# Two VectorE operands moved to PSUM: the bucket counts as seven scans, and the left comparisons

## The chip, the core and the metric

The kernel runs on one core of a Trainium2 chip. The time is the device time of one execution in microseconds (us); the median of three runs is compared. The core has TensorE (PE in the rows; PEld is its weight load), VectorE (DVE), ScalarE (ACT), GpSimd (POOL) and SyncE (SP, which here only issues DMAs). Data lies in SBUF (the large on-chip memory) or in PSUM (eight banks of 512 fp32 numbers in each of 128 partitions, where TensorE writes its results).

## The reference

Two layers of a graph network over 6250 nodes of 256 features and 206,250 edges (`src`, `dst`, sorted by `dst`). Cut to what matters here:

```python
# layer 0: messages of the edges, summed at dst
e   = relu(ea @ ee_w1 + ee_b1) @ ee_w2 + ee_b2
agg = segment_sum(x[src] + e, dst)
h   = (1 + eps) * x + agg            # then three dense layers with layer norms
# layer 1: two weighted sums over the same edges
a_in  = segment_sum((h @ W_in + b_in)[src] * iw[:, None], dst)
a_out = segment_sum((h @ W_out + b_out)[dst] * ow[:, None], src)
# then gates from a_in, a_out and h
```

The second sum of layer 1 goes to `src`, and the edges are sorted by `dst`. So the kernel sorts, while it makes the edge sum of layer 0, each chunk of edges by the block of its `src`, and uses that order in layer 1.

## The kernel before

The stages run one behind the other: `prepare`, `sum_edges` (here "the edge sum"), a stage for far edges that finds none here, `node_network`, `make_tables`, `sum_features` ("the feature sums"), `gates`. Each engine has its own program, and they meet by semaphores only.

**The edge sum.** 1620 tiles of 128 edges, in 54 chunks of 30 tiles (`CT`); a chunk is 15 pairs of tiles. For each pair GpSimd issues two indirect DMAs (`sum_terms<-x_plus_b`, L565), each of which gathers 128 rows by `src`, into a ring of six pairs. TensorE makes the hidden layer of the pair after next (`edge_network`, L586, L588), ScalarE applies the relu (L673), VectorE makes the low part (`low_parts`, L777), and TensorE adds the pair up with its one-hot matrix (`sum_pair`, L603). TensorE and VectorE take the pairs in an order written out by hand, and the sorting of the chunk is spread over the pairs between them. At step 0 VectorE makes `oh`, the one-hot matrix of buckets: 50 buckets times 30 tiles, 1500 numbers in a partition (`bucket_hots`, L785). At step 1 `count_up` (L791) counts in each bucket how many of the tiles so far fell into it: one scan over the 1500 numbers, state = state * `again` + `oh`, where `again` is 1 everywhere and 0 at the first tile of each bucket, which starts the count anew. TensorE adds the counts of all partitions up to ranks (`sum_ranks`, L617 and L619, behind pair 2, then behind 3 and 4), VectorE reads them (L798), sums them over the buckets (L804), and at steps 6 to 11 makes the matrices that move the records (L813, L816).

**The feature sums.** 324 groups of five tiles (`GT`), in six loop bodies of 54 groups. GpSimd gathers each tile's rows (`sum_rows<-feat_in`, L1554) into a ring of three groups, ScalarE multiplies them by `iw` (`high_parts`, L1654), VectorE makes the low parts (`low_parts`, L1704), TensorE sums the group (`sum_group`, L1604). Between two groups TensorE does two chunks of the other sum: `build` (L1571) multiplies `left` by `right`, ScalarE copies the product, `apply` (L1581) uses it. VectorE makes `left` by one comparison of 512 numbers (L1714: the row of numbers `iota` against the places in `rec_at`), and `right` by four operations of 128 (L1717). On VectorE the order of a step is: left, four rights, left, four rights, then five low parts, which wait for ScalarE.

Functions that the diff touches and those that call them:

Of the kernel before, what the change touches and what calls it, by code (L numbers as in the profile page):

```python
# [5 lines left out]
P = 128  # L6
ALU = mybir.AluOpType
# [3 lines left out]
BF16 = mybir.dt.bfloat16  # L11
# [24 lines left out]
CT = 30  # L36
# [8 lines left out]
BUCKETS = NB + 1  # L45
# [36 lines left out]
def gnn_kernel(nc, a, out):  # L82

    with ExitStack() as whole:
# [34 lines left out]
        with nc.sbuf_tensor("near_first", [P, TILES + THIRD], F32) as t["near"]:  # L119
            prepare(nc, a, dram, t)  # L120
            sum_edges(nc, a, dram, t)
        sum_edges_far(nc, a, dram, t)
        node_network(nc, a, dram, t)
        with nc.sbuf_tensor("rec_at_sb", [P, NCH, 2, RW], U8) as t["rec_at"], \
                nc.sbuf_tensor("rec_ow_sb", [P, NCH, BUCKETS], F32) as t["rec_ow"], \
                nc.sbuf_tensor("self_ow", [P, NB], F32) as t["self_ow"]:
            make_tables(nc, a, dram, t)
            sum_features(nc, a, dram, t)
# [281 lines left out]
def sum_edges(nc, a, dram, t):  # L410

    acc, near, iota, rank = t["acc"], t["near"], t["iota"], t["rank"]
    bodies = NCH // 2
    with nc.cleanup_on_exit(), ExitStack() as s:
        n = Cleared(nc, "sum1", s)
# [10 lines left out]
        oh = n.sb("oh", [P, BUCKETS, CT], BF16)  # L427
        oh_t = n.sb("oh_t", [P, CT, BUCKETS], BF16)
        upto = n.sb("upto", [P, BUCKETS, CT], BF16)
        again = n.sb("again", [P, BUCKETS, CT], BF16)  # L430
        place = n.sb("place", [P, BUCKETS, CT], BF16)
        slot = n.sb("slot", [P, 2, UNIT, P], BF16)
        fields = n.sb("fields", [P, 2, UNIT, FIELDS, BUCKETS], BF16)
# [15 lines left out]
        ps_put = n.ps("ps_put", [P, 512])  # L449
        put_sort = ps_put[:, 0:SORT_W]  # L450
        put_rank = ps_put[:, SORT_W:SORT_W + CT]
        ps_rank = n.ps("ps_rank", [P, 512])
        ps_m = ps_rank
        ps_rec = n.ps("ps_rec", [P, 512])

        consts, b1_loaded, b1_steps = n.sem("consts"), n.sem("b1_loaded"), n.sem("b1_steps")
# [7 lines left out]
        turns, turns_v, turns_sp = n.sem("turns"), n.sem("turns_v"), n.sem("turns_sp")  # L464
# [5 lines left out]
        oh_ready, oh_turned, upto_ready = n.sem("oh_ready"), n.sem("oh_turned"), n.sem("upto_ready")  # L470
# [273 lines left out]
        def _(v):  # L744
# [2 lines left out]
            v.sem_inc(moved_added, 1)  # L747
            v.sem_inc(sort_used, 1)
            v.memset(one[:], 1.0)
            v.memset(again[:], 1.0).then_inc(turns_v, 1)  # L750
            v.memset(rec_at[:], 0)
            v.memset(ones_b[:], 1.0)
            v.tensor_copy(iota_b[:], iota[:])
            v.wait_ge(turns_v, 1)
            v.memset(again[:, :, 0], 0.0)
            v.wait_ge(earlier_set, 2)
            v.tensor_copy(earlier_b[:], earlier[:]).then_inc(ones_set, 1)  # L757
            v.wait_ge(ones_set, 1)
# [29 lines left out]

            def count_up(c):
                v.wait_ge(oh_ready, c + 1)  # L790
                v.tensor_tensor_scan(upto[:].rearrange("p s t -> p (s t)"), again[:].rearrange("p s t -> p (s t)"),  # L791
                                     oh[:].rearrange("p s t -> p (s t)"), 0.0, ALU.mult, ALU.add
                                     ).then_inc(upto_ready, 1)

            def read_ranks(c, piece):
                v.wait_ge(rank_summed, c * 3 + piece + 1)
# [49 lines left out]
            def body(i, first=False):  # L846
                for u in range(BODY):
                    k, step = u // PAIRS, u % PAIRS
                    c = i * 2 + k
                    low_parts(i, u + 1)  # L850
                    if step == 0:
                        bucket_hots(c)
                    elif step == 1:
                        count_up(c)
                        if not first or k:
                            moving(c - 1)
                    elif 3 <= step <= 5:
                        read_ranks(c, step - 3)
                        if step == 5:
                            reduce_ranks(c)  # L860
                    elif 6 <= step <= 11:
                        make_unit(c, step - 6)
                        if step in (7, 9) and (not first or k):
                            add_window(c - 1, step // 2 - 3)
                    elif step == PAIRS - 1:
                        add_weights(c)
# [584 lines left out]
def sum_features(nc, a, dram, t):  # L1451

    acc, ident, iota = t["acc"], t["ident"], t["iota"]
    rec_at, rec_ow = t["rec_at"], t["rec_ow"]
    bodies = SGS // BODY_SGS
    with ExitStack() as s:
        n = Names(nc, "sum2", s)
# [7 lines left out]
        left = n.sb("left", [P, 2, SB, P])  # L1466
# [6 lines left out]
        ps = n.ps("ps", [P, 2, 512])  # L1473
        ps_m = n.ps("ps_m", [P, 512])
        ps_part = n.ps("ps_part", [P, 2, SB, P])
        ps_out = n.ps("ps_out", [P, CC, SB, P])

        consts = n.sem("consts")
        index_loaded = [n.sem(f"index_loaded{u}") for u in range(BODY_SGS)]
        gathered = [n.sem(f"gathered{u}") for u in range(RING2)]  # L1480
        near_loaded = [n.sem(f"near_loaded{u}") for u in range(WIN)]
# [1 line left out]
        turns, turns_v, turns_sp, turns_a = n.sem("turns"), n.sem("turns_v"), n.sem("turns_sp"), n.sem("turns_a")  # L1483
# [11 lines left out]
        def count(body, j, c):  # L1495
            return body * BODY_STEPS + j * NCH + c
# [198 lines left out]
        def _(v):  # L1695
            v.sem_inc(low_ready, RING2)
            v.sem_inc(moved_added, 1)
            v.wait_ge(consts, 16)

            def low_parts(body, g):  # L1700
# [8 lines left out]
            def sides(body, j, c, size):  # L1709
                step = count(body, j, c)  # L1710
                v.wait_ge(built, step + 1)
                blocks = bass.ds((body * BODY_SGS + j) * SB, size)
                slot_dst = rec_at[:, c, 1, blocks].unsqueeze(2).to_broadcast([P, size, P])
                v.tensor_tensor(left[:, c % 2, 0:size, :], iota[:].unsqueeze(1).to_broadcast([P, size, P]), slot_dst,  # L1714
                                ALU.is_equal)
                for b in range(size):
                    ins = v.tensor_scalar(right[:, c % 2, b, :], iota[:], record[:, 0, c, b:b + 1],  # L1717
                                          record[:, 1, c, b:b + 1], ALU.is_equal, ALU.mult)
                ins.then_inc(sides_ready, 1)
# [28 lines left out]
            with v.Fori(0, bodies) as i:  # L1748
                take_records(i * BODY_SGS, SB)
                sides(i, 0, 0, SB)  # L1750
                low_parts(i, 0)
                for j in range(BODY_SGS):
                    if j:
                        take_records(i * BODY_SGS + j, SB)
                        sides(i, j, 0, SB)
                    for p in range(NCH // 2):
                        g = j * (NCH // 2) + p
                        sides(i, j, 2 * p + 1, SB)
                        if 2 * p + 2 < NCH:
                            sides(i, j, 2 * p + 2, SB)  # L1760
                        if g + 1 < BODY_GROUPS:
                            low_parts(i, g + 1)
                        if g >= CHUNK_GROUPS:
                            c = i * BODY_CHUNKS + g // CHUNK_GROUPS - 1
                            if g % CHUNK_GROUPS == 0:
                                moving(c)
                            if g % CHUNK_GROUPS in (2, 4):
                                add_window(c, g % CHUNK_GROUPS // 2 - 1)
                        if p == 1:
                            own_weights(i * BODY_SGS + j, SB)  # L1770
                    v.wait_ge(sides_ready, count(i, j, NCH))
                moving(i * BODY_CHUNKS + BODY_CHUNKS - 1)
                for side in range(2):
                    add_window(i * BODY_CHUNKS + BODY_CHUNKS - 1, side)
# [319 lines left out]
```

## Time and profile before

| | us |
|---|---|
| three runs | 6466.7, 6469.2, 6470.06; median 6469.2 |
| the profiled execution, its own time | 6472.72 |
| its span | 6470.9 |
| edge sum (142 to 2315 us in the span) | 2173 |
| feature sums (3765 to 6165 us) | 2400 |
| busy in the whole span | TensorE 5768.2, VectorE 4652.0, GpSimd 3418.1, ScalarE 2939.7 |

Busy time is a sum of an engine's instructions over all stages. Each stage has its own bound, so the rows below are read stage by stage, and a busy TensorE can hold waiting inside an instruction.

### The profile page before, as it was taken

The numbers are of one execution on the slowest core, as the hardware profiler recorded it, in microseconds if no ns is written. First come the engines' busy times: TensorE is split into PE (matmuls) and PEld (weight loads), VectorE is DVE, ScalarE is ACT, GpSimd is POOL, SyncE is SP. The second block draws the span as 40 slices with busy tenths as digits, with TensorE's granted clock in tenths as the row PEclk, the third lists the DMA queues.
The fourth block names the chain that finished last, engine by engine and source line by source line (L and its number), as shares of the span: only waits on it lengthen the run. The fifth ranks groups of instructions, "written<-read, shape, count | busy, mean of one in ns | idle before, by whom it ended". The sixth has DMA issues, their size and how long they took to land. (4 is left out here: it accounts for less than half of the span.)

```text
span 6470.9 us, 109928 instructions
## 1 busy us (share of the span) xinstructions
PE 5768.2 (89%) x27431; PEld 3498.1 (54%) x27431; DVE 4652.0 (72%) x9581; ACT 2939.7 (45%) x6585; POOL 3418.1 (53%) x3252
## 2 busy tenths in 40 slices
PE   1888888888888879999999779999999999999989
PEld 0444444444444445555555446666666666666644
DVE  7888888888888844555455567778787777778645
ACT  2666666666666633333333024444444444444322
POOL 1777777777777710000000057777777777777400
PEclk9999999999999989999999889999999999999999
DMA  6888888888888830000000456566565656656522
GB/s 218 272 273 274 273 272 276 272 275 272 272 274 271 271 102 5 6 5 5 6 5 5 144 183 182 166 185 185 174 184 172 184 169 185 185 168 187 141 78 65
DMA packets 610111, 1106.49 MB, mean 171 GB/s; under 512 B 114307, under 2 KB 387910, under 8 KB 609478
## 3 DMA queue, kind: packets, MB, share of 16 engines
q0 software_dynamic: 207360, 637.22, 32.7%
q1 hardware_dynamic: 342278, 346.09, 16.6%
q10 hardware_dynamic: 60096, 119.04, 5.7%
q8 instruction: 129, 2.11, 0.1%
q14 instruction: 248, 2.03, 0.1%
HBM read 942.97 MB, written 159.03 MB: 170 GB/s over the span
## 5 line engine op out<-in xcount | busy, mean ns | idle before, releaser
L1554 POOL DMA_INDIRECT sum_rows<-feat_in,sum_index x1620 | 1753.9, 1083 | 2033.9 <-DMA sum_index<-in_src 1480.9
L565 POOL DMA_INDIRECT sum_terms<-x_plus_b,sum_index x1620 | 1662.5, 1026 | 500.0 <-issue 420.5
L1581 PE MATMUL sum_ps_out<-sum_part,sum_near 128*128 128x512 f32 (+1 forms) x2808 | 1265.0, 574 | 45.0 <-ACT sum_part L1662 31.9
L603 PE MATMUL sum_ps<-sum_terms,sum_hot 128*128 128x512 f32 x3240 | 1001.8, 432 | 133.3 <-DVE sum_terms L777 64.6
L1654 ACT ACTIVATE sum_high<-sum_rows,sum_iw 128x256 fp32r<-128x256 f32 x1620 | 681.9, 496 | 854.8 <-DMA sum_rows<-feat_in,sum_index 818.6
L1704 DVE SCALAR_TENSOR_TENSOR sum_rows<-sum_rows,sum_iw,sum_high 128x256 fp32r<-128x256 f32 x1620 | 672.5, 481 | 450.8 <-ACT sum_high L1654 449.9
L673 ACT ACTIVATE sum_terms<-sum_ps_h 128x512 fp32r<-128x512 f32 x812 | 484.1, 596 | 752.4 <-PE sum_ps_h L588 752.3
L1571 PEld LDWEIGHTS sum_ps_part<-sum_right,sum_left 128*128 128x128 f32 x5292 | 681.2, 194 | 256.9 <-issue 149.2
L603 PEld LDWEIGHTS sum_ps<-sum_terms,sum_hot 128*128 128x128 f32 x3240 | 571.5, 194 | 440.3 <-DVE sum_terms L777 232.2
L1571 PE MATMUL sum_ps_part<-sum_right,sum_left 128*128 128x128 f32 x5292 | 724.8, 279 | 87.2 <-DVE sum_right L1717 86.7
L777 DVE SCALAR_TENSOR_TENSOR sum_terms<-sum_ps_h,sum_terms 128x512 fp32r<-128x512 f32 x812 | 553.8, 688 | 334.0 <-ACT sum_terms L673 321.2
L1717 DVE TENSOR_SCALAR sum_right<-iota,sum_record 128x128 f32<-128x128 f32 x2646 | 758.1, 371 | 0.0
L1073 PE MATMUL net_ps_z<-net_w,net_act_t 128*128 128x512 f32 x1568 | 687.3, 596 | 0.2 <-ACT net_act_t L1151 0.2
L1581 PEld LDWEIGHTS sum_ps_out<-sum_part,sum_near 128*128 128x128 f32 x2808 | 474.3, 192 | 380.0 <-issue 313.8
L1662 ACT ACTIVATE sum_part<-sum_ps_part 128x512 f32<-128x512 f32 (+1 forms) x702 | 391.7, 563 | 521.9 <-PE sum_ps_part L1571 518.3
L682 ACT ACTIVATE sum_gaps<-iota,near_first 128x128 bf16<-128x128 f32 x1630 | 540.2, 392 | 1.4 <-DVE sum_earlier_b L757 1.4
L1604 PE MATMUL sum_ps<-sum_high,sum_hot 128*128 128x256 f32 x1620 | 495.6, 340 | 9.3 <-DVE sum_rows L1704 9.0
L588 PE MATMUL sum_ps_h<-sum_w,sum_attr 64*128 64x256 f32 x3248 | 502.5, 388 | 0.0
L1073 PEld LDWEIGHTS net_ps_z<-net_w,net_act_t 128*128 128x128 f32 x1568 | 294.6, 190 | 359.1 <-issue 317.9
L1714 DVE TENSOR_TENSOR sum_left<-iota,rec_at_sb 128x512 f32<-128x512 f32 (+1 forms) x702 | 461.2, 657 | 33.4 <-PE sum_ps_part L1571 29.3
L816 DVE TENSOR_TENSOR sum_fields<-sum_oh_t,sum_ps_put 128x1250 bf16<-128x1250 bf16 x324 | 470.8, 1453 | 0.0
L1230 DVE TENSOR_TENSOR net_z<-net_ps_z,net_bias 128x512 f32<-128x512 f32 x196 | 135.6, 692 | 376.7 <-PE net_ps_z L1073 368.2
(227 smaller groups left out, 7000.3 us busy)
## 6 DMA issues: line engine op xcount, KB each, us to landing
hot<-sum_hot SPq DMA_DIRECT2D x162, 640.0 KB, 6.2
sum_hot<-hot ACTq DMA_DIRECT2D x324, 320.0 KB
sum_near<-feat_out SPq DMA_DIRECT2D x702, 128.0 KB, 2.8
sum_attr<-in_edge_attr SPq DMA_DIRECT2D x324, 160.0 KB, 4.8
sum_terms<-x_plus_b,sum_index POOLq DMA_INDIRECT x1620, 4.6
sum_rows<-feat_in,sum_index POOLq DMA_INDIRECT x1620
acc<-in_x ACTq DMA_DIRECT2D x7, 896.0 KB, 12.7
x_plus_b<-prep_high SPq DMA_DIRECT2D x7, 896.0 KB, 4.4
```

Source lines behind the costliest of these rows:

```text
L565: pool.indirect_dma_start(out=terms[:, r, j, 0, :, :].rearrange("p h c -> p (h c)"), out_offset=None, in_=dram["x_plus_b2"], in_offset=bas ...
L588: mm = nc.tensor.matmul(ps_h[:, u % 2, j, 0:C], attr[rows, k, at, :], w1[rows, :], start=False, stop=True)
L603: mm = nc.tensor.matmul(ps[:], hot[:, (u // THIRD_PAIRS) % 2, 2 * (u % THIRD_PAIRS) + j, :], terms[:, r, j, :, half, :].bitcast(F32R), sta ...
L682: ins = nc.scalar.activation(gaps[:, t_, :], iota[:], ACT.Abs, scale=-1.0, bias=near[:, bass.ds(third * THIRD + t_, 1)])
L777: v.scalar_tensor_tensor(out=terms[:, u % RING, :, 1, 1, :].bitcast(F32R), in0=ps_h[:, u % 2, :, 0:C], scalar=0.0, in1=terms[:, u % RING, ...
L1073: mm = nc.tensor.matmul(ps_z[:, m, :], x, w[:, c, m * 512:(m + 1) * 512], start=c == 0, stop=c == len(chunks) - 1)
L1554: pool.indirect_dma_start(out=rows[:, r, j, :], out_offset=None, in_=dram["feat_in"], in_offset=bass.IndirectOffsetOnAxis(ap=index[:, g // ...
L1571: mm = nc.tensor.matmul(ps_part[:, c % 2, b, :], left[:, c % 2, b, :], right[:, c % 2, b, :], start=b == 0, stop=b == size - 1, skip_group ...
L1581: mm = nc.tensor.matmul(ps_out[:, k, 0:size, :].rearrange("p j n -> p (j n)"), near[:, c % WIN, k * P:(k + 1) * P], part[:, c % 2, 0:size, ...
L1654: ins = nc.scalar.activation(high[:, r, j, :], rows[:, r, j, :], ACT.Copy, scale=iw[:, bass.ds(q * GT + j, 1)])
L1704: ins = v.scalar_tensor_tensor(out=rows[:, r, j, :].bitcast(F32R), in0=rows[:, r, j, :], scalar=iw[:, bass.ds(q * GT + j, 1)], in1=high[:, ...
L1717: ins = v.tensor_scalar(right[:, c % 2, b, :], iota[:], record[:, 0, c, b:b + 1], record[:, 1, c, b:b + 1], ALU.is_equal, ALU.mult)
```

## The change

`count_up` no longer makes one scan over 1500 numbers but seven: six over eight buckets (240 numbers) and one over the last two (60). The pattern `again` in SBUF (bf16) is gone. Its place takes `put_keep`, 240 fp32 numbers in the PSUM bank of `ps_put`, which all seven read. Only the last scan tells TensorE that the counts are there. In the feature sums `iota` is copied once to a PSUM bank (`put_iota`), and the left comparison reads it there.

```diff
@@ sum_edges
-        again = n.sb("again", [P, BUCKETS, CT], BF16)
...
+        SCAN = 8
+        put_keep = ps_put[:, 256:256 + SCAN * CT]
...
-            v.memset(again[:], 1.0).then_inc(turns_v, 1)
+            v.memset(put_keep, 1.0).then_inc(turns_v, 1)
...
-            v.memset(again[:, :, 0], 0.0)
+            v.memset(put_keep.rearrange("p (s t) -> p s t", t=CT)[:, :, 0], 0.0)
...
             def count_up(c):
                 v.wait_ge(oh_ready, c + 1)
-                v.tensor_tensor_scan(upto[:].rearrange("p s t -> p (s t)"), again[:].rearrange("p s t -> p (s t)"),
-                                     oh[:].rearrange("p s t -> p (s t)"), 0.0, ALU.mult, ALU.add
-                                     ).then_inc(upto_ready, 1)
+                for lo in range(0, BUCKETS, SCAN):
+                    hi = min(lo + SCAN, BUCKETS)
+                    ins = v.tensor_tensor_scan(upto[:, lo:hi, :].rearrange("p s t -> p (s t)"),
+                                               put_keep[:, 0:(hi - lo) * CT],
+                                               oh[:, lo:hi, :].rearrange("p s t -> p (s t)"), 0.0, ALU.mult, ALU.add)
+                ins.then_inc(upto_ready, 1)
@@ sum_features
+        put_iota = n.ps("put_iota", [P, 512])
...
+            v.tensor_copy(put_iota[:, 0:P], iota[:]).then_inc(iota_put, 1)
+            v.wait_ge(iota_put, 1)
...
-                v.tensor_tensor(left[:, c % 2, 0:size, :], iota[:].unsqueeze(1).to_broadcast([P, size, P]), slot_dst,
+                v.tensor_tensor(left[:, c % 2, 0:size, :], put_iota[:, 0:P].unsqueeze(1).to_broadcast([P, size, P]), slot_dst,
                                 ALU.is_equal)
```

VectorE's program in the edge sum, from the bucket matrix of the first chunk to the first ranks read, before (the scan stands here under the name of the operation that carries it, SCALAR_TENSOR_TENSOR; `sum_upto` are the counts):

```order
L785 TENSOR_TENSOR sum_oh<-iota_buckets,sum_ps_put 128x1500
L777 SCALAR_TENSOR_TENSOR sum_terms<-sum_ps_h,sum_terms 128x2x256
L791 SCALAR_TENSOR_TENSOR sum_upto<-sum_again,sum_oh 128x1500
L777 SCALAR_TENSOR_TENSOR sum_terms<-sum_ps_h,sum_terms 128x2x256 x2
L798 TENSOR_TENSOR sum_place<-sum_ps_rank,sum_oh 128x510
```

The same place now (lines have moved by 2 to 5):

```order
L787 TENSOR_TENSOR sum_oh<-iota_buckets,sum_ps_put 128x1500
L779 SCALAR_TENSOR_TENSOR sum_terms<-sum_ps_h,sum_terms 128x2x256
L795 SCALAR_TENSOR_TENSOR sum_upto<-sum_ps_put,sum_oh 128x240 x6
L795 SCALAR_TENSOR_TENSOR sum_upto<-sum_ps_put,sum_oh 128x60
L779 SCALAR_TENSOR_TENSOR sum_terms<-sum_ps_h,sum_terms 128x2x256 x2
L803 TENSOR_TENSOR sum_place<-sum_ps_rank,sum_oh 128x510
```

Seven scans stand where one stood; nothing else has moved, and the programs of the other engines are the same.

## Rows read from the trace of the kernel before

**Rows 1.** Stages: us long, busy PE, PEld, DVE, ACT, POOL; PEclk; DMA share; GB/s.

```profile
142.00:2315.00 2173.00, 1878.92 (x10242) 1021.73 (x10240) 1825.45 (x2213) 1350.33 (x2800) 1653.53 (x1611) 0.97 0.86 270
3765.00:6165.00 2400.00, 2258.74 (x11752) 1584.12 (x11752) 1829.82 (x5223) 1077.72 (x2402) 1753.87 (x1620) 0.98 0.59 176
```

**Rows 2.** GpSimd's gathers by source line: ns minimum/median/maximum, first and last start.

```profile
L565 POOL DMA_INDIRECT sum_terms<-x_plus_b,sum_index x1620: 942/946/3986, 130.3 to 2287.8; - x180
L1554 POOL DMA_INDIRECT sum_rows<-feat_in,sum_index x1620: 940/948/3306, 3769.6 to 6075.5; - x180
```

**Rows 3.** Timeline of GpSimd in the edge sum: start, us long.

```profile
1023.93 2.88 POOL L565 DMA_INDIRECT sum_terms<-x_plus_b,sum_index  x1 [0.30 <-issue]
```

**Rows 4.** Timeline of VectorE at the same place.

```profile
1022.79 3.27 DVE L791 TENSOR_TENSOR_SCAN sum_upto<-sum_again,sum_oh 128x1500 bf16<-128x1500 bf16 x1
```

**Rows 5.** The scan by its source line (columns as in rows 2).

```profile
L791 DVE TENSOR_TENSOR_SCAN sum_upto<-sum_again,sum_oh x54: 3273/3273/3346, 141.6 to 2264.6; 128x1500 bf16<-128x1500 bf16 x54
```

**Rows 6.** Timeline of TensorE behind the same scan, with its wait.

```profile
1026.29 0.39 PE L617 MATMUL sum_ps_rank<-sum_oh,sum_earlier_b 128*128 128x510 bf16 x1 [1.53 <-DVE sum_upto L791]
1027.09 1.34 PE L603 MATMUL sum_ps<-sum_terms,sum_hot 128*128 128x512 f32 x4 [0.20 <-DVE sum_terms L777]
```

**Rows 7.** TensorE's waits in the edge sum: us in total, times, longest.

```profile
PE sum_ps_rank L617 <- DVE sum_upto L791: 81.8, 54, 1.6
PE sum_ps L603 <- DMA sum_terms<-x_plus_b,sum_index: 43.6, 36, 3.1
```

**Rows 8.** Two neighbouring chunks, scan to scan (columns as in rows 1).

```profile
1022.79:1063.37 40.58, 35.54 (x190) 19.24 (x190) 33.81 (x43) 25.05 (x52) 31.15 (x31) 0.96 0.86 274
1063.37:1102.53 39.16, 34.00 (x190) 18.48 (x190) 33.88 (x43) 25.06 (x52) 30.25 (x30) 1.00 0.87 279
```

**Rows 9.** VectorE groups with one input in PSUM: count, busy us, mean ns.

```profile
L1230 DVE TENSOR_TENSOR net_z<-net_ps_z,net_bias 128x512 f32<-128x512 f32 x196 | 135.6, 692 | 376.7 <-PE net_ps_z L1073 368.2 <-issue 8.5
L2020 DVE TENSOR_TENSOR acc<-gates_ps_t,gates_gate 128x256 f32<-128x256 f32 x49 | 20.4, 416 | 0.1
```

**Rows 10.** Timeline of VectorE in the feature sums, one step.

```profile
4640.24 2.08 DVE L1704 SCALAR_TENSOR_TENSOR sum_rows<-sum_rows,sum_iw,sum_high 128x256 fp32r<-128x256 f32 x5 [1.07 <-ACT sum_high L1654]
4642.24 0.68 DVE L1714 TENSOR_TENSOR sum_left<-iota,rec_at_sb 128x512 f32<-128x512 f32 x1
4642.84 1.11 DVE L1717 TENSOR_SCALAR sum_right<-iota,sum_record 128x128 f32<-128x128 f32 x4
4643.87 0.68 DVE L1714 TENSOR_TENSOR sum_left<-iota,rec_at_sb 128x512 f32<-128x512 f32 x1
```

**Rows 11.** Timeline of GpSimd at the same place, and at the stage's two ends.

```profile
3769.61 1.25 POOL L1554 DMA_INDIRECT sum_rows<-feat_in,sum_index  x1 [1480.91 <-DMA sum_index<-in_src]
...
4641.93 1.82 POOL L1554 DMA_INDIRECT sum_rows<-feat_in,sum_index  x1 [0.30 <-issue]
4644.05 1.32 POOL L1554 DMA_INDIRECT sum_rows<-feat_in,sum_index  x1 [0.31 <-issue]
...
6073.85 1.32 POOL L1554 DMA_INDIRECT sum_rows<-feat_in,sum_index  x1 [0.30 <-issue]
```

**Rows 12.** Timeline of TensorE: the first matmul of five groups.

```profile
4575.72 0.68 PE L1604 MATMUL sum_ps<-sum_high,sum_hot 128*128 128x256 f32 x1
...
4582.14 0.68 PE L1604 MATMUL sum_ps<-sum_high,sum_hot 128*128 128x256 f32 x1
...
4616.20 0.47 PE L1604 MATMUL sum_ps<-sum_high,sum_hot 128*128 128x256 f32 x1
...
4622.41 0.68 PE L1604 MATMUL sum_ps<-sum_high,sum_hot 128*128 128x256 f32 x1
...
4629.47 0.47 PE L1604 MATMUL sum_ps<-sum_high,sum_hot 128*128 128x256 f32 x1
```

**Rows 13.** GpSimd at the head of a loop body.

```profile
4565.46 0.94 POOL L1554 DMA_INDIRECT sum_rows<-feat_in,sum_index  x1 [11.43 <-PE sum_ps L1604]
```

**Rows 14.** VectorE at the head of the feature sums.

```profile
3768.67 0.27 DVE L1723 CAST sum_record<-rec_at_sb 128x216 f32 x1 [4.89 <-DMA sum_iw<-in_iw]
```

More of the change, by code:

```diff
@@ L1475, in sum_features @@
         ps_part = n.ps("ps_part", [P, 2, SB, P])
+        put_iota = n.ps("put_iota", [P, 512])
         ps_out = n.ps("ps_out", [P, CC, SB, P])
-        consts = n.sem("consts")
+        consts, iota_put = n.sem("consts"), n.sem("iota_put")
         index_loaded = [n.sem(f"index_loaded{u}") for u in range(BODY_SGS)]
```

## The prediction

> **What bounds the kernel now.** I read the stages first [rows 1]. The change touches two of them, the edge sum (2173 us) and the feature sums (2400 us). TensorE is the busiest engine in both (86% and 94%), but neither is simply bound by it, so I went on to the engine that issues the gathers.
>
> In the view of the gathers by line [rows 2] GpSimd needs 0.945 us for one (median 946 and 948 ns), and 0.30 us of issue lies ahead of each, which is the idle time that the timeline shows in brackets [rows 11]. A gather every 1.25 us is its undisturbed pace: 6.25 us for a group of five in the feature sums, 37.5 us for a chunk of 30 in the edge sum. The maxima of 3986 and 3306 ns say that some gathers are held up. The question is by what.
>
> *Edge sum.* The timeline of the two engines side by side gives it. A gather that starts at 1023.93 takes 2.88 us; the scan on VectorE runs from 1022.79 to 1026.06 [rows 3, 4]. The gather ends 0.75 us after the scan's end. I looked at all 54 chunks of this view: 53 gathers are held up by a scan, and all 53 end 0.75 us behind it, with 127.8 us of lengthening in all, 2.4 us a chunk. GpSimd's chunk is thus 37.5 + 2.4 = 39.9 us. The scans repeat every (2264.6 - 141.6)/53 = 40.06 us [rows 5]. So GpSimd is nearly never free, yet TensorE waits for a gather for only 43.6 us in the whole stage, 36 times [rows 7]. Most chunks are set by another chain: TensorE cannot start the ranks before the scan is over and waits 1.53 us for it, in every chunk, 81.8 us in all [rows 6, 7]; the third pair's low part is queued behind the scan on VectorE and TensorE waits for that too [rows 6].
>
> That wait has a second price. Two neighbouring chunks, the same work, took 40.58 us and 39.16 us; in the first the granted clock is 0.96, in the second 1.00 [rows 8]. In the first a spell at 1.2 GHz follows TensorE's idle 1.5 us: the four matmuls behind the wait take 1.34 us [rows 6]. A chunk with such a spell costs 1.4 to 1.5 us more. The mean of 40.06 lies (40.06 - 39.1)/1.5 = 64% of the way to a spell in every chunk, the waits for gathers counted in.
>
> *Feature sums.* From the first gather to the last, 2305.9 us [rows 2]; five times, at the head of a loop body, GpSimd waits some 11.4 us for the ring [rows 13]. The rest is 2249 us for 324 groups, 6.94 us each against 6.25 undisturbed. The excess is 1753.9 busy [rows 1] less 1620 times 0.945, 223 us, and it is what sets the pace, for GpSimd has no other wait. The gather at 4641.93 takes 1.82 us and ends 0.83 us behind the end of the left comparison that starts at 4642.24; the next one takes 1.32 and ends 0.82 behind the end of the next left [rows 10, 11]. 472 gathers end so (first and last in rows 11), with 162 us of lengthening. 211 more end so behind one of the five low parts, 48 us. Behind the rights there is next to nothing. Lefts and low parts have two tensor inputs in SBUF, as the scan has; the many VectorE operations with one input in PSUM (L777, L798, L813, L816, L844) have held up no gather.
>
> TensorE has little room below that. Where the gathers are ahead, its groups start 6.42 and 6.21 us apart, and 7.06 where a window is moved between them, which happens in two steps of six [rows 12]. The floor is (2 x 6.42 + 2 x 6.21 + 2 x 7.06)/6 = 6.56 us a step.
>
> **The change part by part.**
>
> *Left comparison.* Its own time stays: 128x512 with one input in PSUM takes 692 ns [rows 9], the left takes 680 to 690 [rows 10]. What goes is the hold on the gathers. First GpSimd's side: 162/324 = 0.50 us less a group. Part comes back. The low parts hold the ports for 2.0 of some 6.7 us, 30% of the time, in pieces of 0.41 us; a gather that runs free of the lefts meets them by chance, 5 x 0.30 x 0.23 (today's mean, 48/211) = 0.35 us a group, where today they cost 48/324 = 0.15. So 6.94 - 0.50 + 0.20 = 6.64. TensorE's floor of 6.56 is just under that; two paces so close, joined by a ring of three groups, do not mesh perfectly, and I allow 0.08: 6.72. Over 324 groups less the six first ones that saves 0.22 x 318 = 70 us; I take 66, since the first four groups of a body already run at TensorE's pace. Bounds: the whole way to the floor, 0.38 x 318 = 120 us, and 25 us, should the low parts take most of it back.
>
> The Trainium skill speaks here for and against. "SBUF — State Buffer", section "Who interferes with whom", says that a VectorE instruction with two SBUF inputs contends with a GpSimd instruction that reads SBUF, but it infers that `tensor_tensor` takes only the read side of the pair, while the making of DMA descriptors needs the write side. By that the left, a `tensor_tensor`, should hold up nothing and this part be worth 0. The rows above go against the inference. It is a rival below all the same.
>
> The copy into `put_iota` and its wait stand ahead of the stage, where VectorE waits 4.89 us for a load anyway [rows 14]: nothing. If that cover went, it would cost one copy of 128, under 0.5 us. The shorter fill of the pattern in the edge sum happens once, too.
>
> *Seven scans.* One scan of 1500 takes 3.273 us [rows 5]. For what one element costs I take two operations of other lengths: 512 in 692 ns and 256 in 416 [rows 9], 1.08 ns an element and 140 ns fixed. The scan's (3273 - 140)/1500 = 2.09 ns is twice that pace. At this rate six scans of 240 take 0.64 us each and one of 60 takes 0.27, 4.11 us one behind the other. Neighbours on VectorE without a wait between them overlap, though: the left lasts 0.68 and the rights start 0.60 after it [rows 10], 0.08 less. With six overlaps the row of scans is 3.63 us long, 0.36 more than now; without, 0.84. I take 0.36, as the nearest row does. Nothing hides it: TensorE already waits for the scan in every chunk [rows 7], and behind the ranks stand the reads, the sum over buckets and the units on VectorE. A chunk without a spell becomes 39.1 + 0.36 = 39.46, and TensorE's idle time ahead of the ranks 1.89 us instead of 1.53, so the spells should become more frequent, not fewer. Between today's half or so and every chunk I take five in six: 39.46 + 5/6 x 1.5 = 40.71, which is 0.65 us x 54 = 35 us more. Bounds with this scan length: a spell in half the chunks, 40.21 (+8), and in all, 40.96 (+49). The freed GpSimd (2.4 us a chunk) has 37.5 us of work in a chunk of 40.7; it takes away the waits for gathers, which the 39.46 and the spells already leave out.
>
> *Sum.* -66 + 35 = -31 us. The profiled execution's own time is 6472.7, 3.5 above the median of the three runs; 6441.7 less 3.5 gives **6438 us**.
>
> **The rivals.**
>
> *The feature sums gain all they can.* If the low parts meet no more gathers than today, GpSimd's pace is 6.44, below TensorE's 6.56, and the stage gains 115; with a spell in half the chunks the edge sum loses 8. 6362 us. For it: lefts and low parts might not trade places. Against: the gathers' phase is free once the lefts let go.
>
> *The scan gets faster.* If two SBUF inputs and not the recurrence made it take two cycles an element, the scans with the pattern in PSUM take about 2.0 us. TensorE's wait of 1.53 goes with most spells, GpSimd's 37.5 becomes the chunk's bound, some 37.9: -2.2 x 54 = -117, and -66: 6286 us. Against it: operations with two SBUF inputs that are no scans run at one element a cycle (left, 512 in 0.68 us). 
> *Slower: the scans pay in full.* If they don't overlap, a chunk is 39.1 + 0.84 + 1.5 with a spell, 41.4 when nearly all have one: +1.4 x 54 = +75 against -66 gives +9, 6478 us. It decides from the point where the edge sum loses more than 66 us, a chunk of 41.3 us. For it: the whole length is exposed. Against: every pair of neighbours in the rows overlaps.
>
> *The left's PSUM operand frees nothing.* Then the feature sums stay and the edge sum loses 35: 6504 us. By the skill's inference above. Against: 472 gathers with the same distance to a left's end.
>
> **How the numbers follow.** Forecast 0.58; full gain 0.15; faster scan 0.04; scans in full 0.15; nothing freed 0.08. About 0.2% (13 us) is what a measurement tells from no change. In the first case nearly all lies below 6456: faster 0.51, same 0.07. Scans in full: same 0.07, slower 0.07, faster 0.01. The second and third are faster, the last slower. Together faster 0.71, same 0.14, slower 0.15. The forecast's own range is 6400 to 6465; for 8 in 10 it takes in most of the full gain and of the slower case: 6378 to 6485.
>
> **What the profile after would show.** Scans at 0.65 and 0.27 us, 3.6 us from the first start to the last end; no gather above 1.0 us in the edge sum; TensorE's wait for the counts near 1.9 us a chunk, and chunks near 39.5 and 41.0 us; no wait for gathers. In the feature sums gathers held up by low parts alone, GpSimd busy near 1600 us, groups 6.7 us apart. The prediction is wrong if scans take about one cycle an element, if gathers are still held up behind a left, if low parts hold them up far more than 0.35 us a group, or if spells at 1.2 GHz vanish.

## The result and the profile after

| | before | after |
|---|---|---|
| median of four runs, us | 6469.63 | 6405.02 |
| range, us | 6466.7 to 6476.26 | 6400.78 to 6406.59 |
| ratio (95% interval) | | 0.9898 (0.9881 to 0.9915) |

The change makes the kernel 64.6 us (1.0%) faster. The forecast was 31 us faster, a little under half of what came; the time itself lies in the stated range. The profiled execution took 6406.59 us, with a span of 6404.8.

First the gathers by line in the changed kernel, which answer to [rows 2] (ns minimum/median/maximum, first and last start), and the same two as groups (busy us, mean ns, idle time and what ended it):

```profile
L567 POOL DMA_INDIRECT sum_terms<-x_plus_b,sum_index x1620: 940/946/1169, 131.0 to 2323.1; - x180
L1560 POOL DMA_INDIRECT sum_rows<-feat_in,sum_index x1620: 940/946/2750, 3808.2 to 6009.2; - x180
```

```profile
L1560 POOL DMA_INDIRECT sum_rows<-feat_in,sum_index x1620 | 1606.7, 992 | 2079.3 <-DMA sum_index<-in_src 1484.1 <-issue 493.6 <-PE sum_ps L1610 101.6
L567 POOL DMA_INDIRECT sum_terms<-x_plus_b,sum_index x1620 | 1531.5, 945 | 665.6 <-issue 457.9 <-PE sum_ps L605 203.7 <-DMA sum_index<-in_src 4.0
```

Two stages moved, in opposite directions. The feature sums start 38.6 us later (3808.2 against 3769.6), so what lies ahead of them, the edge sum, is that much longer. From their first gather to their last it is 2201.0 us against 2305.9, 104.9 less. 38.6 less 104.9 is -66.3, and the two spans differ by 66.1: nothing else changed.

**Edge sum.** The scans by source line, TensorE's waits with them, and VectorE and TensorE in one chunk:

```profile
L795 DVE TENSOR_TENSOR_SCAN sum_upto<-sum_ps_put,sum_oh x378: 255/630/650, 143.6 to 2305.0; 128x240 bf16<-128x240 f32 x162, 128x60 bf16<-128x60 f32 x27
```

```profile
PE sum_ps_rank L619 <- DVE sum_upto L795: 96.6, 54, 1.8
PE sum_ps L605 <- DVE sum_terms L779: 77.6, 238, 1.6
```

```profile
1038.09 3.56 DVE L795 TENSOR_TENSOR_SCAN sum_upto<-sum_ps_put,sum_oh 128x240 bf16<-128x240 f32 x7
1041.57 0.60 DVE L839 TENSOR_SCALAR sum_moved<-iota,shift 128x128 f32<-128x128 f32 x2
```

```profile
1041.88 0.39 PE L619 MATMUL sum_ps_rank<-sum_oh,sum_earlier_b 128*128 128x510 bf16 x1 [1.81 <-DVE sum_upto L795]
1042.10 0.38 PE L621 MATMUL sum_ps_rank<-sum_upto,sum_ones_b 128*128 128x510 bf16 x1
1042.68 1.67 PE L605 MATMUL sum_ps<-sum_terms,sum_hot 128*128 128x512 f32 x4 [0.20 <-DVE sum_terms L779]
```

A scan of 240 takes 0.63 us and the row of seven 3.56, against 3.27 for the one [rows 4, 5]. No gather is held up any more: the longest takes 1169 ns, where it was 3986. But that buys little: TensorE's waits for gathers, 43.6 us before [rows 7], are all but gone (3.6 us, once), while its wait for the counts has grown from 81.8 to 96.6 us, 1.8 a chunk, and behind it stands the third pair's low part as before (the 0.20). The four matmuls behind the wait take 1.67 us instead of some 1.2: the granted clock has dropped to 1.2 GHz here too. The chunk from this scan to the next, and the stage (columns as in [rows 1]):

```profile
1038.09:1078.95 40.86, 35.50 (x190) 19.16 (x190) 34.09 (x49) 25.04 (x52) 28.28 (x31) 0.96 0.83 266
142.00:2355.00 2213.00, 1910.81 (x10252) 1033.19 (x10250) 1840.67 (x2538) 1352.22 (x2803) 1522.92 (x1612) 0.96 0.83 265
```

40.86 us stands for nearly all: of 53 chunks 49 hold a spell at half clock (median 40.86 us), 4 do not (39.37). Before, 34 of 53 did (40.58), and 19 did not (39.09). (A chunk is counted from scan to scan, and has a spell where the granted clock of the trace falls to half within it.) So a chunk pays 0.28 us for the longer row of scans, and 1.49 for a spell, and there are 15 more spells.

**Feature sums.** VectorE and GpSimd in a step, which answer to [rows 10, 11], the groups' matmuls by line, and the stage, which answers to [rows 1]:

```profile
4646.83 0.68 DVE L1722 TENSOR_TENSOR sum_left<-sum_put_iota,rec_at_sb 128x512 f32<-128x512 f32 x1
4647.43 1.10 DVE L1725 TENSOR_SCALAR sum_right<-iota,sum_record 128x128 f32<-128x128 f32 x4
4649.23 2.07 DVE L1712 SCALAR_TENSOR_TENSOR sum_rows<-sum_rows,sum_iw,sum_high 128x256 fp32r<-128x256 f32 x5 [0.70 <-ACT sum_high L1660]
4651.22 0.69 DVE L1722 TENSOR_TENSOR sum_left<-sum_put_iota,rec_at_sb 128x512 f32<-128x512 f32 x1
```

```profile
4646.07 0.95 POOL L1560 DMA_INDIRECT sum_rows<-feat_in,sum_index  x1 [0.30 <-issue]
4647.33 0.95 POOL L1560 DMA_INDIRECT sum_rows<-feat_in,sum_index  x1 [0.30 <-issue]
4649.83 1.11 POOL L1560 DMA_INDIRECT sum_rows<-feat_in,sum_index  x1 [0.30 <-issue]
4651.24 0.95 POOL L1560 DMA_INDIRECT sum_rows<-feat_in,sum_index  x1 [0.30 <-issue]
```

```profile
L1610 PE MATMUL sum_ps<-sum_high,sum_hot x1620: 274/283/684, 3820.6 to 6023.0; 128*128 128x256 f32 x180
```

```profile
3803.00:6100.00 2297.00, 2217.44 (x11752) 1575.79 (x11752) 1853.16 (x5224) 1108.78 (x2402) 1606.73 (x1620) 0.98 0.61 184
```

The left takes its 0.68 us as before, and gathers pass beside it in their 0.95; the one at 4649.83, beside the low parts, takes 1.11. GpSimd's busy time is 1606.7 us, 147 less; its lengthening fell from 223 to 76 us, of which 253 gathers that end 0.8 us behind a low part make 58. None ends so behind a left; 128 end so behind a right, but by 10 us in all. Inside a loop body TensorE's groups now start 6.60 us apart (mean over 318), before 6.93. TensorE is busy for 97% of the stage, 94% before.

### The profile page after: what moved, and what is told of

Same layout as the page of the kernel before. It is cut to its first block and busy times, and to the rows that moved or that the text cites. A ratio compares the mean times of both kernels' runs of the same rounds, so it can differ in the third digit from the quotient of the medians.

```text
span 6404.8 us, 110254 instructions
## 1 busy us (share of the span) xinstructions
PE 5755.4 (90%) x27431; PEld 3499.8 (55%) x27431; DVE 4688.3 (73%) x9906; ACT 2971.6 (46%) x6585; POOL 3140.0 (49%) x3252
## 5 line engine op out<-in xcount | busy, mean ns | idle before, releaser
L1560 POOL DMA_INDIRECT sum_rows<-feat_in,sum_index x1620 | 1606.7, 992 | 2079.3 <-DMA sum_index<-in_src 1484.1
L567 POOL DMA_INDIRECT sum_terms<-x_plus_b,sum_index x1620 | 1531.5, 945 | 665.6 <-issue 457.9
L605 PE MATMUL sum_ps<-sum_terms,sum_hot 128*128 128x512 f32 x3240 | 1015.7, 437 | 103.7 <-DVE sum_terms L779 77.6
L1725 DVE TENSOR_SCALAR sum_right<-iota,sum_record 128x128 f32<-128x128 f32 x2646 | 773.7, 369 | 0.0
L1610 PE MATMUL sum_ps<-sum_high,sum_hot 128*128 128x256 f32 x1620 | 509.7, 349 | 8.7 <-DVE sum_rows L1712 8.7
L1722 DVE TENSOR_TENSOR sum_left<-sum_put_iota,rec_at_sb 128x512 f32<-128x512 f32 (+1 forms) x702 | 458.6, 653 | 37.8 <-PE sum_ps_part L1577 33.7
```

The source lines that it names most:

```text
L567: pool.indirect_dma_start(out=terms[:, r, j, 0, :, :].rearrange("p h c -> p (h c)"), out_offset=None, in_=dram["x_plus_b2"], in_offset=bas ...
L605: mm = nc.tensor.matmul(ps[:], hot[:, (u // THIRD_PAIRS) % 2, 2 * (u % THIRD_PAIRS) + j, :], terms[:, r, j, :, half, :].bitcast(F32R), sta ...
L1560: pool.indirect_dma_start(out=rows[:, r, j, :], out_offset=None, in_=dram["feat_in"], in_offset=bass.IndirectOffsetOnAxis(ap=index[:, g // ...
L1610: mm = nc.tensor.matmul(ps[:, (g // CHUNK_GROUPS) % 2, 0:C], hot[:, r, j, :].bitcast(F32R), rhs, start=at + j + half == 0, stop=at == CHUN ...
```

## The experiments

Each ratio is to the kernel before, run beside it on the same chip, and holds its 95% interval. Where a time in us is compared across kernels, it comes from the profiled executions.

**The left alone, the scans alone.**

```diff
 # e1: before, and only
-                v.tensor_tensor(left[:, c % 2, 0:size, :], iota[:].unsqueeze(1)...
+                v.tensor_tensor(left[:, c % 2, 0:size, :], put_iota[:, 0:P].unsqueeze(1)...
 # e2: the changed kernel, with that line as before
```

> Only the left comparison reads its numbers from PSUM; the counts stay one scan with both inputs in SBUF. Theory (the two parts are independent, and the left's part was undersized in the forecast): the feature sums run 104 us shorter from the first group to the last, as in the changed kernel, the edge sum is as before with scans 40.06 us apart; 6469.6 - 104 = 6366 us. Rival (the feature sums gained in part from something that the scans changed): they gain the forecast 66 us, 6404 us. Gathers held up behind a left: none; behind low parts about 58 us in all.

> Only the counts are seven scans with the pattern in PSUM; the left comparison is as before. Theory: the scans' 0.29 us more a chunk and a spell at 1.2 GHz in nearly every chunk make the edge sum 38 us longer; 6469.6 + 38 = 6508 us, feature sums as before (groups 6.93 us apart in a body). Rival (the freed gathers are worth more than the scans cost): at or below 6470 us.

The left alone: ratio 0.9822 (0.9809 to 0.9836), the scans alone 1.0056 (1.0042 to 1.007). The product is 0.9877, and both together measured 0.9898 (0.9881 to 0.9915). Groups start 6.61 us apart with the left alone, 6.94 with the scans alone; gathers held up behind low parts cost 62.5 us with the left alone. So the left gave everything and the scans took some 0.6% back; the 0.2% between the product and what both together measured is within the intervals. The rival, that the feature sums owed part of their gain to the scans, is out. Without the scans the left's kernel is faster than the changed one. Its gathers by line:

```profile
L565 POOL DMA_INDIRECT sum_terms<-x_plus_b,sum_index x1620 | 1668.5, 1030 | 499.9 <-issue 420.3 <-PE sum_ps L603 75.5 <-DMA sum_index<-in_src 4.1
L1555 POOL DMA_INDIRECT sum_rows<-feat_in,sum_index x1620 | 1608.3, 993 | 2076.4 <-DMA sum_index<-in_src 1480.5 <-issue 493.3 <-PE sum_ps L1605 102.7
```

The edge sum's gathers are held up as before (1030 ns on average against 945), those of the feature sums are as free as in the changed kernel.

**Cut or place?**

```diff
 # e3: the kernel before, and
-                v.tensor_tensor_scan(upto[:]..., again[:]..., oh[:]..., 0.0, ALU.mult, ALU.add).then_inc(upto_ready, 1)
+                for lo in range(0, BUCKETS, 8):
+                    hi = min(lo + 8, BUCKETS)
+                    ins = v.tensor_tensor_scan(upto[:, lo:hi, :]..., again[:, lo:hi, :]..., oh[:, lo:hi, :]...)
+                ins.then_inc(upto_ready, 1)
```

> Seven scans as in the changed kernel, but with the pattern in SBUF as before; left comparison as before. Tells the cut from the place. Theory (the length of the row of scans sets the chunk, the place of the pattern only frees gathers that nobody waits for): the same 6508 us as with the pattern in PSUM, scans of 0.63 us, gathers still held up, in pieces, by 1 to 2.4 us a chunk. Rival (the place matters for the time of the stage): gathers held up by 2.4 us and a chunk of over 41 us, 6530 us or more; or, if the PSUM operand made each scan slower, under 6490 us.

Ratio 1.0073 (1.0056 to 1.0091), against 1.0056 with the pattern in PSUM; the intervals overlap. Scan group and gathers:

```profile
L793 DVE TENSOR_TENSOR_SCAN sum_upto<-sum_again,sum_oh 128x240 bf16<-128x240 bf16 (+1 forms) x378 | 193.5, 581 | 0.0
```

```profile
L565 POOL DMA_INDIRECT sum_terms<-x_plus_b,sum_index x1620 | 1565.0, 966 | 634.6 <-issue 457.9 <-PE sum_ps L603 172.8 <-DMA sum_index<-in_src 3.9
```

The scans take the same time wherever the pattern lies (581 ns on average here, 579 in the changed kernel). It is the cut that costs. The cut alone also frees most of the gathers, since a gather is held up by a single short scan at most: 1565 us busy, 34 above the undisturbed 1531, where the one long scan cost 132. That is 0.6 us a chunk, less than the 1 to 2.4 expected. The place in PSUM takes the last 34 us away, and nobody waits for them.

**A smaller cut.** The scans read the pattern as one flat row of numbers, so it lies in the bank in full; as bf16, 17 buckets of it fit into the free columns of the bank, and three scans do.

```diff
 # e4: e1, and
-        again = n.sb("again", [P, BUCKETS, CT], BF16)
+        put_keep = ps_put[:, 256:512].bitcast(BF16)
...
+                for lo, hi in RANK_PIECES:      # (0, 17), (17, 34), (34, 50)
+                    ins = v.tensor_tensor_scan(upto[:, lo:hi, :]..., put_keep[:, 0:(hi - lo) * CT], oh[:, lo:hi, :]...)
+                ins.then_inc(upto_ready, 1)
```

> Left comparison in PSUM, and three scans (17, 17 and 16 buckets) one behind the other, with a bf16 pattern of 510 numbers in PSUM. Theory (price of a cut 0.05 us, so two cuts 0.1 us; gathers free): the row of scans is 3.37 us, a chunk without a spell 39.15 us, with one 40.65; the waits for gathers of before go. If spells come in two of three chunks as before: 40.1 us a chunk, edge sum as before, 6366 us in all. If spells come in every chunk: 40.65, 6398 us.

Ratio 0.9825 (0.981 to 0.9841), the same as the left alone (0.9822). The row of scans is 3.37 us; chunks take 39.19 us without a spell (23 of 53) and 40.67 with one (30). The first branch of the expectation holds: the whole freeing of the gathers is worth about what two cuts, 0.1 us a chunk, cost. (The 30 spells are no clear fall from the 34 of the kernel before: the left alone, whose edge sum is the same program, had 37.)

**An earlier signal.** As e4, but each scan tells TensorE of its own piece, so the first ranks can be summed under the other two scans.

```diff
-                ins.then_inc(upto_ready, 1)
+                    (each scan) .then_inc(upto_ready, 1)
...
-                if piece == 0:
-                    pe.wait_ge(upto_ready, c + 1)
+                pe.wait_ge(upto_ready, c * 3 + piece + 1)
```

> As the kernel with three scans in one place and the left in PSUM, but each scan tells TensorE of its own piece, so the first ranks can start 2.2 us earlier. Theory (the third pair's low part is queued behind the three scans on VectorE, and TensorE needs it next): the wait moves from the counts to the low part and only the 0.6 us of the first ranks is saved, 39.5 us a chunk, 20 to 35 us less than with one signal, ratio 0.978. Rival (the wait for the counts was the cost): 38.5 us a chunk or less, ratio 0.970.

Ratio 0.9853 (0.9838 to 0.9869): neither came true, it is no faster than one signal. TensorE in a chunk:

```profile
1032.88 0.39 PE L617 MATMUL sum_ps_rank<-sum_oh,sum_earlier_b 128*128 128x510 bf16 x1
1033.11 0.38 PE L619 MATMUL sum_ps_rank<-sum_upto,sum_ones_b 128*128 128x510 bf16 x1
1035.37 1.43 PE L604 MATMUL sum_ps<-sum_terms,sum_hot 128*128 128x512 f32 x4 [1.88 <-DVE sum_terms L777]
1036.92 1.06 PE L589 MATMUL sum_ps_h<-sum_w,sum_attr 64*128 64x256 f32 x4
```

The ranks are early, and the wait stands in front of the third pair: its low part is queued behind all three scans. That much was expected; that the 0.6 us of the ranks would be saved was not sound, since the ranks of e4 run while VectorE is still busy ahead of that same low part. A chunk without a spell takes 39.16 us, as in e4. But the idle time is now one piece of 1.88 us, where in e4 the ranks stood inside it, and 45 chunks of 53 hold a spell instead of 30.

**The scans spread.** Three pieces at steps 1, 2 and 3, so that a low part stands behind each; then, in e9, the first ranks are read ahead of the third piece.

```diff
 # e5: e7, and in VectorE's body
                     elif step == 1:
-                        count_up(c)
+                        count_up(c, 0)
...
+                    elif step == 2:
+                        count_up(c, 1)
                     elif 3 <= step <= 5:
+                        if step == 3:
+                            count_up(c, 2)
                         read_ranks(c, step - 3)
 # e9: the same, with read_ranks(c, step - 3) ahead of "if step == 3"
```

> Left comparison in PSUM; three scans with a bf16 pattern in PSUM, spread over steps 1, 2 and 3 of the chunk, each telling TensorE of its own piece. Theory (TensorE's wait for the scan, and the spell at 1.2 GHz behind it, are what the scan costs): the wait of 1.5 us a chunk goes, spells nearly all go, a chunk takes 37.9 us (not under GpSimd's 37.5) against 40.0 with three scans in one place; 113 us less than that kernel, ratio to the kernel before 0.965. Rival (the work is only moved, VectorE pays it a step later): chunks stay at 39 us or more, ratio 0.975 to 0.983.

> As the kernel with the scans spread, but at step 3 VectorE reads the first ranks before it makes the third scan. There TensorE waited 85.8 us in all for this read, 1.6 us a chunk, queued behind the third scan. Theory (the chunk is set by such waits of TensorE for VectorE, until GpSimd's 37.5 us bound it): the wait goes and a chunk takes 37.6 to 38.0 us, 35 to 55 us less than with the scan first, ratio to the kernel before 0.963. Rival (the wait only moves to the second or third read): 38.6 us a chunk, ratio 0.970.

Ratios 0.9705 (0.9692 to 0.9719) and 0.9644 (0.9631 to 0.9658). No chunk of either holds a spell (PEclk 1.00 in the stage), and all 53 have nearly one length, 38.66 us in e5 and 37.91 in e9. The stage in e9, and the longest waits of TensorE in e5 and e9:

```profile
142.00:2205.00 2063.00, 1809.61 (x10250) 999.66 (x10250) 1836.11 (x2322) 1340.76 (x2803) 1527.34 (x1611) 1.00 0.89 285
```

```profile
PE sum_ps_rank L617 <- DVE sum_place L799: 85.8, 54, 1.7
```

```profile
PE sum_ps_rank L617 <- DVE sum_place L799: 82.0, 108, 1.0
```

VectorE and TensorE in a chunk of e5, behind the third scan:

```profile
1035.82 1.15 DVE L792 TENSOR_TENSOR_SCAN sum_upto<-sum_ps_put,sum_oh 128x480 bf16<-128x480 bf16 x1
1036.88 0.66 DVE L799 TENSOR_TENSOR sum_place<-sum_ps_rank,sum_oh 128x510 bf16<-128x510 f32 x1
1037.69 0.38 PE L617 MATMUL sum_ps_rank<-sum_oh,sum_earlier_b 128*128 128x510 bf16 x1 [1.57 <-DVE sum_place L799]
```

e5 lay between theory and rival: the spells went, but a wait of 1.6 us a chunk came back in front of the second ranks (the first read was queued behind the third scan), and chunks kept 38.66 us instead of the 37.9 expected. e9 only swaps two operations on VectorE and saves 0.75 us a chunk, as its theory had it; at 37.91 it is within 0.4 us of GpSimd's 37.5. Its waits for the reads sum up to nearly e5's in the view, in 108 pieces instead of 54, none over 1.0 us; what fell are TensorE's waits for low parts, from 67.5 to 41.4 us in the stage. So the wait named in the expectation did move to other reads, as the rival said, but the chunk became shorter all the same. e9 is the fastest version here: 6254.79 us against 6486.11 for the kernel before on that chip.

**What sets the feature sums now?**

```diff
 # e6: the changed kernel, and GpSimd gathers range(GT - 1); the fifth tile by a plain DMA
+                act.dma_start(rows[:, r, GT - 1, :], dram["feat_in"][0:P, :]).then_inc(hot_loaded[r], 16)
+                act.wait_ge(hot_loaded[r], (body * (BODY_GROUPS // RING2) + g // RING2 + 1) * 32)
 # e8: the same without any DMA for the fifth tile
```

> The changed kernel, but GpSimd gathers only four of each group's five tiles in the feature sums; the fifth tile takes the first 128 rows of the table, loaded by a plain DMA from ScalarE's queue, so its terms are other numbers. GpSimd's pace falls to about 5.3 us a group. Theory (in the changed kernel TensorE sets the pace of the feature sums, GpSimd only disturbs it): groups 6.50 to 6.56 us apart in a body instead of 6.60, 15 to 30 us less, ratio to the kernel before 0.986. Rival (gathers still set the pace): groups 6.3 us apart or less, 100 us less, ratio 0.975.

> The changed kernel, but in the feature sums each group gathers four of its five tiles and the fifth is left as it lies in the buffer (ones at first, then what the low parts leave there): the gathers of every fifth tile are left out of the computation, all operations on it stay. GpSimd's undisturbed pace falls to 5.0 us a group. Theory (in the changed kernel TensorE sets the pace and GpSimd only disturbs it): groups 6.50 to 6.56 us apart in a body, 12 to 30 us less than the changed kernel, ratio to the kernel before 0.986. Rival (gathers still set the pace): below 6.4 us apart, 65 us less or more, ratio under 0.980.

e6 missed both: ratio 1.0347 (1.0331 to 1.0363). It made a new wait. ScalarE issues the fifth tile's DMA and then waits for it in its own queue:

```profile
4707.32 0.46 ACTq L1658 DMA_DIRECT2D sum_rows<-feat_in  x1
4710.99 2.10 ACT L1662 ACTIVATE sum_high<-sum_rows,sum_iw 128x256 fp32r<-128x256 f32 x5 [3.75 <-DMA sum_rows<-feat_in]
```

It says nothing on the question, so e8 asks it without the DMA. Ratio 0.9866 (0.9851 to 0.9882), groups 6.60 us apart, as in the changed kernel. GpSimd there has time to spare:

```profile
POOL sum_rows L1560 <- PE sum_ps L1610: 560.3, 297, 15.9
```

560 us of waiting for TensorE instead of 102, and not 0.01 us off the group: in the changed kernel the gathers no longer set the pace. TensorE does: from 3900 to 6000 us in the trace of e8 it is idle for 43 us in all. 6.60 us is its floor, a little above the 6.50 to 6.56 that was expected.

## Why the prediction was right in its mechanism and wrong in its size

- *A scan holds up a gather to its end; with one input in PSUM none does.* Right, and the same for the left. (Before, each of the 54 scans held up one gather, by 131 us in all; the prediction counted 53 and 127.8.) The Trainium skill's inference in "SBUF — State Buffer", section "Who interferes with whom", that a `tensor_tensor` with two SBUF inputs leaves descriptor making alone, does not hold here: moving one of the left's inputs took 147 us off GpSimd's busy time (e1 shows the same 1608 us).
- *The scan keeps its rate.* Right. 630 ns for 240 elements against 0.64 forecast; e3 shows the place of the pattern to make no difference. That is what the Trainium skill's "DVE: opcode table, instruction layouts, handler registers and perf-mode slots", section "Datapath and trigger behaviour", leads one to expect; the page itself does not speak of where the operands lie, the runs do.
- *The row of scans is 0.36 us longer.* 0.28, nearly right. Neighbours overlap by the forecast 0.08; the scans themselves are a little shorter, 0.63 and 0.26 us instead of 0.64 and 0.27, 0.07 in all.
- *The edge sum loses 35 us.* It lost 38. The frequency of the spells was the uncertain term, five in six were forecast and 49 of 53 came. That the two agree so well is luck in part: five in six was a choice between half and all, and 0.13 us a chunk too little for spells stood against 0.09 too much for the chunk without one. That the gathers were not this stage's bound was right: e2 and e4 show their freeing to be worth next to nothing.
- *The feature sums gain 66 us.* The failed step. The saving is 104.9 us, 0.33 a group instead of 0.22. The sum was 6.94 - 0.50 + 0.20 = 6.64 for GpSimd's pace, then + 0.08 for the meshing with TensorE, 6.72. The first mis-sized term is the 0.20 that was to come back from the low parts. Their hold was to rise from 0.15 to 0.35 us a group; it rose to 58/324 = 0.18. With the other small lengthenings GpSimd's pace is 6.25 + 76/324 = 6.48, which is below TensorE's, so the stage went over to TensorE. The second is the 0.08: groups start 6.60 us apart both in the changed kernel and with GpSimd far ahead (e8), so the meshing cost nothing. The floor itself, 6.56 from a few steps, was 0.04 low. The rival of the full gain had the right mechanism for this stage (both terms at nothing) with 115 us; the 105 measured lie nearer to it than to the forecast.

The traces show which factor of the 0.35 = 5 x 0.30 x 0.23 was wrong. The first two say how many gathers meet a low part by chance, 1.5 a group, and that holds: counted by their starts, 485 of 1620 gathers begin while a low part runs in the changed kernel, and 508 did before. The 0.23 us was the mean of the 211 gathers alone that a low part had lengthened before; most of those that begin in a low part were not held up by it. The 48 us of before, divided by the 508, are 0.09 us each, and 5 x 0.30 x 0.09 = 0.14 is what the low parts cost a group all along. They had met the gathers by chance before the change too, and nothing was to come back from the lefts. In the changed kernel 257 of the 485 take over 0.02 us more than 0.945, and of the other 228, 215 begin less than 0.05 us or more than 0.30 us after a low part's start (it lasts 0.48, the next starts 0.40 after it). Why those get through was not tested by an experiment.

## What to carry to other kernels

Ask of every two-input VectorE operation beside a stream of gathers where its inputs lie, but first ask who waits for the gathers: the same step was worth 110 us in one stage and nothing in the other. A long operation that an engine waits for should not be cut in place, since each cut costs; spread between the operations queued behind it, it gave 115 us (spans of 6367.6 us in e4, 6253.0 in e9), where the whole change gave 65. An earlier signal is worth nothing while the next thing needed stands behind the same work. And what buys nothing now may count once the chunk is shorter: at e9's 37.91 us GpSimd's 37.5 is close, so there the pattern's place in PSUM may well be worth something, which no run tried.

## What the runs showed of the hardware

- A gather that GpSimd issues while VectorE runs an operation with both tensor inputs in SBUF ends 0.75 to 0.83 us after that operation's end, if it is held up at all: behind a scan of 3.27 us 54 of 54 were, of those that began in a low part of 0.48 us about half. In a row of short ones it slips in between: 1565 us busy behind seven scans of 0.63 us, 1663 (1620 times 1026 ns in the group of the kernel before) behind one of 3.27.
- The size of TensorE's wait ahead of the ranks does not say by itself how many chunks have a spell at 1.2 GHz. With 1.5 us and then 0.2, the ranks between them, 34 of 53 had one (the kernel before; 37 in e1), with 1.6 and 0.2 (e4) 30, with 1.81 and 0.20 (the changed kernel) 49, with 1.88 in one piece (e7) 45. With one of 1.57 between full pairs (e5), none. Nor does the sum of all of TensorE's idle time in a chunk settle it: 5.3 us in the changed kernel, but 5.2 both in the kernel before and in e7, with 34 and 45 spells. Each cost 1.5 us. What in the pattern of work decides was not separated.
- Scans on bf16 numbers in a PSUM bank (e4) run at the rate of those on fp32 numbers there: 1200 ns for 510 elements. From the 630 ns for 240 and 256 for 60 on fp32 numbers (changed kernel), 2.08 ns an element and some 0.13 us fixed, comes an estimate of 1190.
